# Splitting nine of the routed experts' weights beside the first attention groups instead of in the prepare stage

### What does this kernel compute?

```python
xn = _layernorm(x)                       # x: (4, 1024, 256)
# attention: 16 heads of 16, causal softmax, output projection
# experts, for x = xn as (4096, 256):
scores = softmax(einsum('th,eh->te', x, gate_w))        # 16 experts
topk_w, topk_idx = top_k(scores, 4)                     # then made to sum to 1
g = einsum('th,ehi->tei', x, w_gate)                    # i = 176
u = einsum('th,ehi->tei', x, w_up)
a = silu(g) * u * combine[:, :, None]
y = einsum('tei,eih->th', a, w_down)
y = y + silu(x @ sw_gate) * (x @ sw_up) @ sw_down       # width 352
x = x + attention(xn) + y
```

### What was edited?

Prepare splits one routed expert in each chunk from the second on (seven in all), at the chunk's end, and the shared halves at the end of the first chunk. The other nine routed experts are loaded by the SyncE queue during the last stage, into two staging areas that lie in the buffers of the gathered rows and of the attention's output. They are split in pieces: gate and up of expert k at slot 2 + 5k, counted from the first group's start, and down two slots later, the high part on ScalarE and, one slot behind it, the low part on VectorE. The first gathers, the first routed unit and the first copy into the output buffer wait for the last of these splits. In prepare, TensorE turns the next chunk's rows between the two halves of this chunk's values instead of ahead of the logits, and ScalarE copies the logits out ahead of the turned columns.

```diff
+        s.EARLY = NCH - 1
...
-                for n in range(EPC):
-                    e = c * EPC + n
-                    pool.wait_ge(lo_made, 2 * (c * EPC + n + 1))
-                    load_expert(n, *(w[bass.ds(e, 1)].rearrange("o r c -> (o r) c") for w in (s.w_gate, s.w_up, s.w_down)))
+                if more(p, last):
+                    pool.wait_ge(lo_made, 2 * (c + 1))
+                    load_expert(p, *(w[bass.ds(c, 1)].rearrange("o r c -> (o r) c") for w in (s.w_gate, s.w_up, s.w_down)))
...
-            def weights_high(c, n):
-                (gh, _), (dh, _) = expert_parts(c, n)
-                done = 0 if c is None else c + 1
-                act.wait_ge(gu_in[n], 48 * (done + 1))
+            def weights_high(e, n, loads):
+                (gh, _), (dh, _) = expert_parts(e)
+                act.wait_ge(gu_in[n], 48 * loads)
                 act.activation(gh, gu[:, n], ACT.Copy, scale=WS).then_inc(hi_made, 1)
                 act.activation(dh, dn[:, n], ACT.Copy, scale=WS).then_inc(hi_made, 1)
...
-                weights_high(c, 0)
                 product(c, 2)
                 product(c, 3)
-                if more(p, last):
-                    columns(c + 1, 1 - p)
                 act.wait_ge(lg_done, c + 1)
                 act.activation(s.logits[:, bass.ds(c * TPC, TPC), :], lg[:, :, :], ACT.Copy,
                                scale=1.0 / (XS * WS)).then_inc(lg_out, 1)
-                weights_high(c, 1)
+                if more(p, last):
+                    columns(c + 1, 1 - p)
+                if isinstance(c, int) and c == 0:
+                    for n in range(SH):
+                        weights_high(E + n, n, 1)
+                else:
+                    weights_high(c - 1, 1 - p, (c - p) // 2 + 1 + p)
...
-            for n in range(SH):
-                weights_high(None, n)
...
-                weights_low(c, 0)
                 low_half(c, 2)
                 low_half(c, 3)
                 values(c, 0)
                 values(c, 1)
-                weights_low(c, 1)
+                if isinstance(c, int) and c == 0:
+                    for n in range(SH):
+                        weights_low(E + n, n, n)
+                else:
+                    weights_low(c - 1, 1 - p, c + 1)
...
-            for n in range(SH):
-                weights_low(None, n)
...
-                if more(p, last):
-                    turn(c + 1, 1 - p)
                 if began:
                     pe.wait_ge(lg_out, c)
...
+                    if i == 1 and more(p, last):
+                        turn(c + 1, 1 - p)
...
+        stage = [XG[:, :, :, :, :].rearrange("p g a c t -> p (g a c t)").bitcast(F32),
+                 YA[:, :, :].rearrange("p t d -> p (t d)")]
+        GUW = HC * 2 * I
+        gu_stage = [t[:, 0:GUW].rearrange("p (c a i) -> p c a i", c=HC, a=2) for t in stage]
+        dn_stage = [t[0:IP, GUW:GUW + 2 * D].rearrange("p (c n) -> p c n", c=2) for t in stage]
+        WEIGHTS_FROM, WEIGHTS_STEP = 2, 5
+        LATER = E - s.EARLY
...
+        def weights_at(g, n, half):
+
+            k = g * SLOTS + n - WEIGHTS_FROM - 2 * half
+            return k // WEIGHTS_STEP if k >= 0 and k % WEIGHTS_STEP == 0 and k // WEIGHTS_STEP < LATER else None
...
+            pool.wait_ge(wlo_done, 2 * LATER)
             for r in range(GB):
                 gather(r)
...
+            def load_weights(e):
+                if e >= 2:
+                    sp.wait_ge(wlo_done, 2 * (e - 1))
+                elif e == 1:
+                    sp.wait_ge(added[0], 16)
+                    sp.wait_ge(cleared, 32)
+                for a, w in enumerate((s.w_gate, s.w_up)):
+                    sp.dma_start(gu_stage[e % 2][:, :, a, :], w[s.EARLY + e].rearrange("(c p) i -> p c i", p=P)).then_inc(we_in[e % 2], 16)
+                sp.dma_start(dn_stage[e % 2], s.w_down[s.EARLY + e].rearrange("(c p) n -> p c n", p=IP)).then_inc(we_in[e % 2], 16)
...
+            load_weights(0)
             send_max(0)
...
+                    e = weights_at(g, n, 0)
+                    if e is not None and e + 1 < LATER:
+                        load_weights(e + 1)
...
                     pe.wait_ge(xc_done, x + 1)
+                    if x == 0:
+                        pe.wait_ge(wlo_done, 2 * LATER)
...
                     dve.wait_ge(cleared, 32)
+                    dve.wait_ge(wlo_done, 2 * LATER)
...
+            def weights_low(e, part):
+                dve.wait_ge(whi_done, 2 * e + part + 1)
+                of, to = ((gu_stage[e % 2], s.gu_w[:, s.EARLY + e].rearrange("p b c (a i) -> p b c a i", a=2)),
+                          (dn_stage[e % 2], s.dn_w[:, s.EARLY + e]))[part]
+                dve.scalar_tensor_tensor(out=to[:, 1], in0=of, scalar=WS, in1=to[:, 0], op0=ALU.mult,
+                                         op1=ALU.subtract).then_inc(wlo_done, 1)
...
+                    for half in range(2):
+                        if weights_at(g, n - 1, half) is not None:
+                            weights_low(weights_at(g, n - 1, half), half)
...
+            def weights_high(e, part):
+                if part == 0:
+                    act.wait_ge(we_in[e % 2], 48 * (e // 2 + 1))
+                of, to = ((gu_stage[e % 2], s.gu_w[:, s.EARLY + e].rearrange("p b c (a i) -> p b c a i", a=2)),
+                          (dn_stage[e % 2], s.dn_w[:, s.EARLY + e]))[part]
+                act.activation(to[:, 0], of, ACT.Copy, scale=WS).then_inc(whi_done, 1)
...
+                    for half in range(2):
+                        if weights_at(g, n, half) is not None:
+                            weights_high(weights_at(g, n, half), half)
```

More of the change, by code:

```diff
@@ L156, in prepare @@
     MO = D // P
-    EPC = E // NCH
-    assert EPC == SH == 2 and NCH % 2 == 0 and NCH >= 6 and s.QC == 2 and s.HG == 2 * MO
+    assert SH == 2 and NCH % 2 == 0 and NCH >= 6 and s.QC == 2 and s.HG == 2 * MO
     with ExitStack() as ctx:
@@ L167, in prepare @@
         bvb = sb("bvb", [P, D])
-        gu = sb("gu_stage", [P, EPC, HC, 2, I])
-        dn = sb("dn_stage", [IP, EPC, 2, D])
+        gu = sb("gu_stage", [P, SH, HC, 2, I])
+        dn = sb("dn_stage", [IP, SH, 2, D])
         X = sb("X", [P, 2, TPC, D])
@@ L192, in prepare @@
         const_set = sem("const_set"); const_made = sem("const_made"); wo_clear = sem("wo_clear"); wo_in = sem("wo_in")
-        gu_in = [sem(f"gu_in{i}") for i in range(EPC)]; hi_made = sem("hi_made"); lo_made = sem("lo_made")
+        gu_in = [sem(f"gu_in{i}") for i in range(SH)]; hi_made = sem("hi_made"); lo_made = sem("lo_made")
         w_in = sem("w_in"); w_scaled = sem("w_scaled"); b_in = sem("b_in"); w_hi = sem("w_hi"); w_lo = sem("w_lo"); v_ones = sem("v_ones"); k_ones = sem("k_ones"); half_made = sem("half_made"); b_scaled = sem("b_scaled")
@@ L340, in one, with expert_parts @@
             return t.rearrange("p o c n -> p (o c) n")
-        def expert_parts(c, n):
-            e = slice(E + n, E + n + 1) if c is None else bass.ds(c * EPC + n, 1)
+        def expert_parts(e):
+            e = slice(e, e + 1) if isinstance(e, int) else bass.ds(e, 1)
             return ([one(s.gu_w[:, e, a]).rearrange("p c (a i) -> p c a i", a=2) for a in range(2)],
@@ L481, in values, with weights_low @@
                         op0=ALU.mult, op1=ALU.add).then_inc(v_out, 1)
[L483 to L486, removed]
+            def weights_low(e, n, k):
+                (gh, gl), (dh, dl) = expert_parts(e)
+                dve.wait_ge(hi_made, 2 * k + 1)
                 dve.scalar_tensor_tensor(out=gl, in0=gu[:, n], scalar=WS, in1=gh,
                                          op0=ALU.mult, op1=ALU.subtract).then_inc(lo_made, 1)
-                dve.wait_ge(hi_made, 2 * done + 2)
+                dve.wait_ge(hi_made, 2 * k + 2)
                 dve.scalar_tensor_tensor(out=dl, in0=dn[:, n], scalar=WS, in1=dh,
@@ L923, in attention_and_experts @@
         late_in = [sem(f"late_in{i}") for i in range(GB)]
+        we_in = [sem("we_in0"), sem("we_in1")]; whi_done = sem("whi_done"); wlo_done = sem("wlo_done")
         xp_done = sem("xp_done"); xc_done = sem("xc_done"); gu_done = sem("gu_done"); th_done = sem("th_done")
```

### What does the profiler show before the change?

The page is one execution under the profiler, slowest core; times in us unless marked ns, Lnnn a source line. Parts: engine busy times, 40 slices in busy tenths (PEclk is TensorE's granted clock), DMA queues, the critical chain, the costliest instruction groups (busy, mean ns, idle before and its releaser), DMA issues.

```text
span 1190.8 us, 26395 instructions
## 1 busy us (share of the span) xinstructions
PE 1000.6 (84%) x8634; PEld 524.1 (44%) x8634; DVE 862.7 (72%) x1790; ACT 655.0 (55%) x1219; POOL 582.9 (49%) x529
## 2 busy tenths in 40 slices
PE   2877416999989898999998989898989899999875
PEld 1454302444434444544444445444444454444433
DVE  5888787888877767677877766767676767677443
ACT  4777501554535665466666755565656555666431
POOL 6333217777660555356565643565656524644000
PEclk9888755999989999999999999998999999999888
DMA  6998826223232444455454534544454525354602
GB/s 167 280 293 280 247 77 202 62 73 95 70 108 74 96 80 90 78 94 88 94 98 85 99 73 72 99 87 83 74 103 72 110 37 118 62 97 57 137 1 36
DMA packets 99484, 126.41 MB, mean 106 GB/s; under 512 B 24873, under 2 KB 83514, under 8 KB 98834
## 3 DMA queue, kind: packets, MB, share of 16 engines
q0 software_dynamic: 41632, 60.79, 28.4%
q1 hardware_dynamic: 57730, 63.99, 18.3%
HBM read 71.63 MB, written 57.80 MB: 109 GB/s over the span
## 4 chain that ended last, share of the span: by engine, by line
PE 56%; DVE 12%; issue 8%; ACT 4%; DMA 3%; SPq 2%; POOL 0%; ACTq 0%; DVEq 0%
PE gup L1231 12%; PE pvp L1154 11%; PE outs L1258 9%; DVE part L1324 6%; PE smp L1110 6%; PE turn L1243 5%; PE stp L1135 4%; PE outs L1161 4%; PE turn L1201 2%; ACT XC L1511 1%; PE smp L1093 1%; DVE sg L1376 1%; DVE hf L1381 1%; DMA Qs<-nm 1%; ACT th L1500 1%
## 5 line engine op out<-in xcount | busy, mean ns | idle before, releaser
L1494 ACT ACTIVATE probs<-stp 128x1024 f32<-128x1024 f32 (+1 forms) x320 | 300.7, 940 | 281.7 <-PE stp L1135 277.2
L1324 DVE TENSOR_REDUCE part<-smp 128x2 f32<-128x256 f32 (+2 forms) x372 | 345.9, 951 | 44.2 <-PE smp L1093 26.6
L1231 PE MATMUL gup<-gu_w,XC 128*128 (+1 forms) x1152 | 210.4, 319 | 11.7 <-DVE hf L1381 11.4
L952 POOL DMA_INDIRECT XG<-xrow_d,slots x144 | 147.2, 1022 | 80.8 <-issue 40.2
L959 POOL DMA_INDIRECT out<-Y,slots x72 | 117.6, 1633 | 132.8 <-ACT Y L1527 100.9
L1258 PE MATMUL outs<-dn_w,h 88*128 (+1 forms) x1248 | 182.1, 278 | 0.2
L959 POOL DMA_INDIRECT acc_d<-Y,slots x72 | 115.3, 1601 | 121.0 <-ACT Y L1527 98.7
L1154 PE MATMUL pvp<-probs,Vs 128*32 128x512 f32 (+3 forms) x1536 | 166.7, 506 | 1.8 <-DVE probs L1423 1.4
L1376 DVE SCALAR_TENSOR_TENSOR sg<-th,gup 128x176 f32<-128x176 f32 x208 | 70.0, 337 | 129.1 <-ACT th L1500 126.7
L941 POOL DMA_INDIRECT slot_d<-entry,slot_i x128 | 127.3, 995 | 42.9 <-issue 42.9
L1110 PE MATMUL smp<-Ks,Qs 48*128 48x128 f16 (+2 forms) x744 | 112.5, 341 | 42.2 <-DVE part L1324 24.5
(11 more groups left out here) (174 smaller groups left out, 1143.5 us busy)
## 6 DMA issues: line engine op xcount, KB each, us to landing
rb<-rsum_d SPq DMA_DIRECT2D x60, 128.0 KB
Ks<-k_d SPq DMA_DIRECT2D x96, 64.0 KB
Qs<-q_d SPq DMA_DIRECT2D x96, 64.0 KB
v_d<-V SPq DMA_DIRECT2D x8, 544.0 KB, 4.9
Vs<-v_d SPq DMA_DIRECT2D x16, 272.0 KB, 3.2
acc_d<-YA SPq DMA_DIRECT2D x1, 4224.0 KB, 16.8
X<-L_attn_x POOLq DMA_DIRECT2D x8, 512.0 KB, 4.8
xrow_d<-XR SPq DMA_DIRECT2D x8, 512.0 KB, 4.9
```

Source lines behind the costliest of these rows:

```text
L952: pool.indirect_dma_start(XG[:, q].rearrange("p a c t -> p (a c t)"), None, s.xrow_d, bass.IndirectOffsetOnAxis(ap=slots[:, r, 0:1], axis= ...
L1231: last = pe.matmul(gup[:, 0:2 * I], columns[:, a, h], weights_of(s.gu_w, e, b, h, slice(0, 2 * I)), start=n == 0, stop=n == 5)
L1324: last = dve.tensor_reduce(part[:, g % 2, k0 // CH, :, j, t], banks[:, :, col:col + w], AX.X, ALU.max)
L1494: act.activation(to, of, ACT.Exp, scale=float(DK) ** -0.5 / QS ** 2).then_inc(exp_done, 1)
```

### How long did it take before?

| | |
|---|---|
| time, median of 3 (lowest to highest) | 1192.67 us (1189.87 to 1193.5) |
| profiled execution: its own time, its span | 1192.4 us, 1190.8 us |
| TensorE (PE) busy | 1000.6 us, 84% |
| VectorE (DVE) busy | 862.7 us, 72% |
| ScalarE (ACT) busy | 655.0 us, 55% |
| GpSimd (POOL) busy | 582.9 us, 49% |
| granted TensorE clock, mean of the span | 0.935 |
| moved by DMA | 126.41 MB, mean 106 GB/s |

### What was expected?

The prediction took VectorE to bound prepare, with the DMA share as tight, and VectorE's maximum and TensorE's scores to alternate in the attention groups. 1192.7 - 14 + 8 gave about 1186.5 us, within 1178 to 1195.

### Did it help?

The edit hardly moved the run time (-0.39%).

The changed kernel takes 1187.89 us, median of 22 runs (1176.91 to 1194.66); the kernel before takes 1192.37 us, also of 22. The ratio is 0.9961, 95% interval 0.9943 to 0.9979, that is about 4.6 us faster.

A forecast was written before the change was run, and what follows sets the result against it.

The forecast's parts named there:

- The sum: Whole kernel: 1192.7 us, less 14 in prepare, plus 8 between the first attention groups, gives about 1186.5 us.
- VectorE bounds prepare, 14 us come off.: Prepare: VectorE, busy 18.31 of 20 us, sets its length; nine splits of 1.57 us fewer take 14 us off.
- TensorE's order should no longer hold the shorter chunk back.: Prepare: the turn moves behind logits and first values, work about as long as TensorE's wait of about 3 us.
- The rival that transfers bound the chunks: Prepare: transfers let chunks win only 10 us; part of a slower case of about 1198 us; chance of slower 0.16.
- 8 of the 14 us come back in the first groups.: First attention groups: 14.1 us of splits in some 44 slots; VectorE's idle 17% absorbs part, 8 us reach the path.
- The gathers should not move.: Gathers, waiting for the last split, start behind GpSimd's scatter of slots anyway; no change in time claimed.

### Why was the prediction right, and where its steps were not?

The forecast was 1186.5 us (1178 to 1195, faster at 0.67); the time is 1187.89 us, ratio 0.9961. The sum held, as a gain in prepare (14 us forecast, 9.9 measured) less a part given back in the first groups (8 us forecast, 3.7 to 7.0 measured). Both terms were too large and of opposite sign; that their errors nearly cancel is luck. The reason given for the first was not the one that counts.

**The main cause.** Prepare ends 9.9 us earlier (route starts at 131.6 us instead of 141.5), and that takes two things at once: 14.1 us less work on VectorE, and a TensorE that no longer stands for 3 us in each chunk, behind which its granted clock fell. Each part alone gains next to nothing:

| | splits in prepare | granted clock, 60 to 120 us | route starts, us | ratio to before |
|---|---|---|---|---|
| kernel before | 18 | 0.86 | 141.5 | 1 |
| turn moved alone | 18 | 0.94 | 140.7 | 0.9992 |
| nine splits moved alone | 9 | 0.86 | 143.4 | 1.0049 |
| nine splits moved, TensorE's wait filled with matmuls that are overwritten | 9 | 1.00 | 133.4 | 0.9959 |
| both (the change) | 9 | 1.00 | 131.6 | 0.9961 |

These starts are of one execution each. In the four executions whose prepare is that of the change, route started between 131.5 and 131.8 us, so the differences of 8 to 12 us are far above the spread. All eighteen splits with the clock held at 1.00 were not run; with the turn moved alone it was 0.94.

**"VectorE bounds prepare, 14 us come off."** The work did go: VectorE is busy 112.6 us ahead of route before and 98.7 after, 13.9 less. But VectorE was not the only bound: it, ScalarE and TensorE wait for each other in a ring. VectorE's waits in prepare, first before the change, then after:

```profile
DVE V L477 <- PE vp L575: 6.5, 13, 1.2
DVE F L469 <- ACT F L389: 4.7, 11, 0.6
```

```profile
DVE F L467 <- ACT F L386: 14.1, 20, 4.3
...
DVE V L475 <- PE vp L573: 0.4, 1, 0.4
```

Taken out alone, the 14.1 us only became waiting: VectorE then waited 16.9 us for TensorE's values (V) instead of 6.5, and 13.1 us for ScalarE's queries and keys (F) instead of 4.7. With the turn moved too the first wait is 0.4 us, but the second stays, at 14.1; before the change a split of VectorE's stood ahead of the third and fourth of a chunk's four such steps and filled part of that time. VectorE's idle time grew by 4.0 us, from 28.85 to 32.84, and -13.9 + 4.0 gives the 9.9 us by which the stage became shorter. The failed step was to price a stage by the busy time removed from its busiest engine.

**"TensorE's order should no longer hold the shorter chunk back."** True, but said as a matter of order, at no price. It is a matter of the clock. With the old order TensorE stood about 3.0 us ahead of the turn in most chunks; with the splits moved alone, the granted clock was 0.56 in the 7 us behind one such wait, and the values took 4.5 us (in the kernel before, 0.79 in the 7.7 us behind one). With the wait filled the clock was 1.00 and they took 2.8; route started 10.0 us earlier, in the same order. The change gets there by putting the logits and the first values (2.4 us) into the wait, so that 0.8 us of it is left, and a second wait of 1.8 us stands later in the chunk; the clock stays at 1.00. The Trainium skill, in "TensorE: Matmul & The Clock Gate", section "HAM oscillation — how this bites in real kernels", tells of a loop whose wait in every round sends the clock back to half rate in every round; the trace with the splits moved alone agrees (0.86 from 60 to 120 us, a fall in each of seven chunks), with a wait for VectorE in place of the page's wait for a transfer. The trace with the turn moved alone agrees only in part: TensorE stood 2.9 to 3.1 us in each of seven chunks, for the turned columns, and the clock fell in three.

**The rival that transfers bound the chunks** finds no support: with the nine splits moved alone the DMA share fell to 0.80 from 0.91 (60 to 120 us), and prepare did not become shorter. In the kernel before, the only wait of VectorE, ScalarE or TensorE for a transfer behind the first loads of prepare was 1.9 us, of ScalarE for weights.

**"8 of the 14 us come back in the first groups."** The direction held, the size was uncertain and stays so. In the profiled executions the first two groups take 123.6 us with the change and 116.5 before, 7.0 more; with the nine splits moved alone they took 123.0, with TensorE's wait filled as well 121.3, and with all splits in prepare and the turn moved 117.0, so the splits' stretch costs 4.3 to 7.1 us by these traces. Leaving the splits out gave 3.7 us in the whole time (0.9930 against 0.9961, intervals that overlap), but its one profiled execution, the longest of twelve, took 123.5 us for the two groups without them. That more work of VectorE there reaches the end is shown more sharply: its low parts made twice cost another 10.2 us of 14.1, while ScalarE's high parts made twice cost 1.7 us (0.9975 against 0.9961), within the interval. VectorE was forecast to be idle for 17% of these groups before the change (16% by the row that was read, 19% over both groups) and to stand at about 95% with the splits; it was then busy 104.8 us of 124, or 85%. Its idle time in the two groups fell from 22.5 to 19.2 us with the first 14 us of splits and not further with the second (20.8). Part of the 7.0 us may be a lower clock (0.96 against 0.98 in the two groups), and part the transfers: VectorE stood 0.9 us for the load of the softmax sums in the second group, and not at all before. How the 7.0 us divide between the pieces, the clock and the transfers stays open.

**"The gathers should not move."** They did not become a limit: the first came at 342.7 us, 350.3 before, and the last split started at 333.5, ahead of the end of GpSimd's scatter of the slots at 336.3.

**Sum.** -9.9 in prepare and between +3.7 and +7.0 in the groups make -2.9 to -6.2 us; measured, -4.6. What happens behind the first two groups is left out of this sum.

### What carries over to other kernels?

Before pricing work taken off the busiest engine, ask which wait takes its place, and look at the granted clock: if TensorE stands in every round of a loop and the clock falls behind it, two changes that are worth nothing alone can pay together, as here with 9.9 us of prepare. An order of TensorE that breaks one long wait into short ones (here 0.8 and 1.8 us instead of 3.0), or even matmuls that are thrown away, can hold the clock. Work moved beside another stage can cost less than its length while its engine has idle time there (here 3.7 to 7.0 us of 14.1), and more once that is used up (10.2 us for the same work again), so double it to see the second price.

### What did the runs show of the hardware that was not expected?

Matmuls whose results are overwritten made the kernel faster: 1.0049 of the time before without them, 0.9959 with them. Waits of TensorE of nearly the same length did not always go with a lower clock: with the nine splits moved alone it fell in each of seven chunks (waits of 3.0 us in most), with the turn moved alone in three of seven (2.9 to 3.1 us). And the time of one kernel goes with the clock that it is granted: of the 22 runs of the changed kernel the fastest, 1176.91 us, had a mean granted clock of 0.957, and one of 1193.16 us had 0.938 (over all 22 the correlation of time and clock is -0.92). A single profiled execution, here 1193.0 us at 0.941, can hide a gain that the medians show.
